# One run of context products per batch, a slot later, with two probability buffers and one FFN up unit moved by a step

## What was changed

Both halves of a batch's context products are issued together in step 1 of the next slot. For the last batch alone (no batch ahead) half 0 stays in step 4. Since the exponentials of batch b now run while the probabilities of b-1 are still needed, `probs` has two buffers, and ScalarE waits for the context products of batch b-2. The wait of TensorE for the turned context moves to the first half. The up unit 3 stands in k = 12 (step 4 of the odd slot) and no longer in k = 11. To make room, the raw FFN weights are loaded into the memory of `out_all`, which is written only later.

```diff
-UP_AT = {7: 0, 8: 1, 10: 2, 11: 3}
+UP_AT = {7: 0, 8: 1, 10: 2, 12: 3}
...
-        up_raw = sb("up_raw", [P, TT, HID])
-        down_raw = sb("down_raw", [P, HT, T])
...
-        probs = sb("probs", [P, NH, TT * T])
+        probs = [sb(f"probs{i}", [P, NH, TT * T]) for i in range(2)]
...
+        up_raw = out_all[:, 0:HT, :].rearrange("p (k a) t -> p k (a t)", k=TT)
+        down_raw = out_all[:, HT:2 * HT, :]
...
             def attend(b, r, half):
                 pe.wait_ge(exp_done, b * NH + (half + 1) * HALF)
                 if half == 0:
                     pe.wait_ge(v_done, b + 1)
+                    if not (isinstance(b, int) and b == 0):
+                        pe.wait_ge(context_turned, b)
...
-                                              v_ones[r][:, t, h, :], probs[:, h, t * T:(t + 1) * T],
+                                              v_ones[r][:, t, h, :], probs[r % 2][:, h, t * T:(t + 1) * T],
...
                     if h == 1 and before:
-                        attend(b - 1, (r - 1) % RING, 1)
+                        for half in range(2):
+                            attend(b - 1, (r - 1) % RING, half)
                     if h == 4:
-                        if before:
-
-                            pe.wait_ge(context_turned, b)
-                        attend(b, r, 0)
+                        if not ahead1:
+                            attend(b, r, 0)
...
-            def exps(b, h):
+            def exps(b, r, h):
                 act.wait_ge(exp_scored, b * NH + (h + 1))
-                if h % HALF == 0 and not (isinstance(b, int) and b == 0):
-
-                    act.wait_ge(attended, b * 2 + (h // HALF - 1))
-                nc.scalar.activation(probs[:, h, :], ps_exp[h % 2][:, :], ACT.Exp, scale=SCALE).then_inc(exp_done, 1)
+                if h % HALF == 0 and not (isinstance(b, int) and b < 2):
+
+                    act.wait_ge(attended, (b - 2) * 2 + (h // HALF + 1))
+                nc.scalar.activation(probs[r % 2][:, h, :], ps_exp[h % 2][:, :], ACT.Exp, scale=SCALE).then_inc(exp_done, 1)
```

More of the change, by code:

```diff
@@ L633, in slot @@
                 for h in steps:
-                    exps(b, h)
+                    exps(b, r, h)
                     if h == 3 and ahead1:
```

## What the kernel has to compute

```python
B, D, T, NH = 16, 128, 256, 8          # dk = 16, hidden 1024
xt = x.transpose(0, 2, 1)
q  = xt @ Wq.T                         # queries, keys and values are the same projection
s  = scale * einsum('bhqd,bhkd->bhqk', qh, qh)
logits = (s * mask_q + (1 - mask_q) * -1e30) * mask_k
ctx = einsum('bhqk,bhkd->bhqd', softmax(logits), qh)
o = (ctx @ Wo.T).transpose(0, 2, 1)
hidden = relu((o @ sign(up).T) * up_scale)
out = x + (hidden @ sign(down).T) * down_scale * output_scale
```

## Where the time went without the edit

| | |
|---|---|
| measured, three runs | 232.79, 234.17, 235.05 us (median 234.17) |
| profiled execution, its own time | 235.46 us |
| span in the trace | 233.8 us |
| TensorE matmuls busy | 196.9 us (84%) |
| VectorE busy | 168.7 us (72%) |
| ScalarE busy | 137.9 us (59%) |
| GpSimd busy | 71.8 us (31%) |
| chain that ended last | PE 59%, DVE 16%, DMA 10%, SP queue 6% |

### Profiler output for the unedited kernel

One profiled execution on the slowest core, in us unless ns is written; L12 is line 12 of the kernel. 1 busy time (PEld: TensorE's weight loads), 2 busy tenths in 40 slices (PEclk: granted clock), 3 DMA queues, 4 the chain that ended last, 5 costly groups with the idle time before them and its releaser, 6 DMA issues.

```text
span 233.8 us, 5527 instructions
## 1 busy us (share of the span) xinstructions
PE 196.9 (84%) x1734; PEld 148.3 (63%) x1734; DVE 168.7 (72%) x354; ACT 137.9 (59%) x311; POOL 71.8 (31%) x86
## 2 busy tenths in 40 slices
PE   0621898957699999999799979997999799999884
PEld 0500254634478877887588758875887588777774
DVE  7721865886637798779877987798779977843572
ACT  2200155946559478946794679476856785688050
POOL 4240001000344047405540474036412741245050
PEclk9999999988979999999999999999999999999999
DMA  5669564698715254526252535254525452010011
GB/s 140 208 170 219 133 185 125 192 301 250 188 39 140 79 140 126 142 80 181 79 137 79 147 114 137 79 137 123 137 79 137 123 137 79 1 48 0 3 45 46
DMA packets 28500, 28.66 MB, mean 123 GB/s; under 512 B 3410, under 2 KB 24582, under 8 KB 28486
## 3 DMA queue, kind: packets, MB, share of 16 engines
q1 hardware_dynamic: 27926, 26.66, 43.1%
q0 software_dynamic: 560, 1.84, 2.2%
HBM read 18.44 MB, written 9.91 MB: 121 GB/s over the span
## 4 chain that ended last, share of the span: by engine, by line
PE 59%; DVE 16%; DMA 10%; SPq 6%; issue 4%; ACT 4%; ACTq 0%; DVEq 0%
PE ps_ctx L450 12%; PE ps_down L476 11%; PE ps_exp L431 10%; PE ps_max L419 9%; DMA stack<-parts_dram 5%; DVE maxima L703 5%; PE ps_up L466 4%; PE ps_down L466 3%; DVE q_parts L695 3%; PE ps_up L399 2%; PE ps_turn L408 2%; SPq L203 2%; PE ps_turn L458 2%; DMA down_raw<-in_down_t 2%; DMA parts_dram<-q_parts 2%
## 5 line engine op out<-in xcount | busy, mean ns | idle before, releaser
L703 DVE TENSOR_REDUCE maxima<-ps_max 128x2 f32<-128x512 f32 x128 | 85.8, 682 | 37.0 <-PE ps_max L419 35.7
L613 ACT ACTIVATE probs<-ps_exp 128x512 f32<-128x512 f32 x128 | 75.6, 600 | 35.8 <-PE ps_exp L431 32.7
L419 PE MATMUL ps_max<-stack 97*128 97x256 bf16 x256 | 52.7, 290 | 11.5 <-DMA stack<-parts_dram 8.0
L431 PE MATMUL ps_exp<-stack 99*128 99x256 bf16 x256 | 52.0, 286 | 7.0 <-DMA stack<-neg_max_rows 4.4
L353 POOL TENSOR_TENSOR hid_lo<-hidden,hid_hi 128x512 fp32r<-128x512 f32 x29 | 37.0, 1277 | 37.3 <-ACT hid_hi L628 36.9
L419 PEld LDWEIGHTS ps_max<-stack 97*128 97x128 bf16 x256 | 25.0, 103 | 20.6 <-issue 9.8
L450 PE MATMUL ps_ctx<-probs,v_ones 128*32 128x256 f32 x512 | 36.6, 405 | 0.0
L431 PEld LDWEIGHTS ps_exp<-stack 99*128 99x128 bf16 x256 | 17.7, 100 | 24.0 <-issue 16.8
L476 PE MATMUL ps_down<-down_sign,hid_hi 128*128 128x256 f32 x112 | 30.9, 307 | 0.0
L476 PE MATMUL ps_down<-down_sign,hid_lo 128*128 128x256 f32 x112 | 28.1, 282 | 0.0
L360 POOL TENSOR_TENSOR out_all<-out_all,x_all (+1 forms) x7 | 8.9, 1271 | 59.1 <-DVE out_all L753 59.1
(11 more groups left out here) (70 smaller groups left out, 292.9 us busy)
## 6 DMA issues: line engine op xcount, KB each, us to landing
stack<-parts_dram SPq DMA_DIRECT2D x16, 384.0 KB
stack<-parts_dram SPq DMA_DIRECT2D x48, 128.0 KB
parts_dram<-q_parts SPq DMA_DIRECT2D x17, 192.0 KB, 2.1
parts_dram<-q_parts SPq DMA_DIRECT2D x17, 128.0 KB, 1.9
parts_dram<-q_parts SPq DMA_DIRECT2D x34, 64.0 KB, 1.8
out<-out_all POOLq DMA_DIRECT2D x7, 256.0 KB, 2.6
up_raw<-in_up_t SPq DMA_DIRECT2D x2, 512.0 KB, 3.4
down_raw<-in_down_t SPq DMA_DIRECT2D x2, 512.0 KB, 4.0
```

The lines of the kernel that those rows point to most:

```text
L419: mm = nc.tensor.matmul(ps_max[h % 2][:, t * T:(t + 1) * T], stack[r][0:K_MASKED, QUERY, h, t * P:(t + 1) * P], stack[r][0:K_MASKED, KEY, ...
L431: mm = nc.tensor.matmul(ps_exp[h % 2][:, t * T:(t + 1) * T], stack[r][0:K_ALL, KEY, h, t * P:(t + 1) * P], stack[r][0:K_ALL, QUERY, h, :], ...
L613: nc.scalar.activation(probs[:, h, :], ps_exp[h % 2][:, :], ACT.Exp, scale=SCALE).then_inc(exp_done, 1)
L703: nc.vector.reduce_max(maxima[:, h // HALF, h % HALF, :], ps_max[h % 2][:, :].rearrange("p (t k) -> p t k", t=TT), AX_X).then_inc(maxed, 1)
```

## Expected

TensorE was taken to bound most of each pair of slots, VectorE's chain of maxima its middle. Terms of 0.8 + 0.5 + 0.3 - 0.4 = 1.2 us per pair, 4 to 7 us in all, gave 238 us, range 232 to 243.

## On the chip

Change in run time: +3.8%.

The changed kernel takes 242.32 us (median of four runs, 240.54 to 243.95) against 233.85 us (four runs, 232.79 to 235.05) of the kernel before. The ratio is 1.0385, with a 95% interval of 1.0326 to 1.0444: 8.5 us slower. The profiled execution has a span of 242.3 us, against 233.8 us before.

A forecast was written before the change was run, and what follows sets the result against it.

The forecast's parts named there:

- The context run of step 4 was a cover: Odd slot, step 4: without this run, about 0.5 us of wait on the relu and 0.3 us at the turning.
- The wait of 1.06 us should grow by about 0.8.: Turning of the maxima, waiting on VectorE: its 1.06 us wait was to grow by about 0.8 us per pair.
- 0.2 us saved per batch.: One of two context runs per slot removed: 0.2 us saved per batch, 0.4 per pair, some 3 us in all.
- The start and the end change little.: Start of the kernel, bound by transfers, and its end: both were to change little.
- The sum: Whole kernel: 0.8 + 0.5 + 0.3 - 0.4 = 1.2 us per pair, 4 to 7 us over six pairs or less.
- The second buffer for the probabilities takes away no wait that shows.: Second buffer for the probabilities: it was to remove no visible wait, so no gain was counted.

## Looking back

### Why the prediction had the direction right and the size wrong

**The main cause.** The kernel became 8.5 us slower because its last up unit now stands in step 4 of the odd slot, right ahead of the query projection that needs the same PSUM bank. With the unit alone moved in the kernel before, the time was 240.37 against 233.27 us; with the unit alone put back in the changed kernel it was 234.91 us. The unit costs 7.1 us and the joined context products 1.6 us, 8.7 by their sum for the 8.5 measured. In each of five pairs TensorE stands 0.55 us at the projection until the relu has emptied the bank, and the projection then takes 0.69 us and not 0.43; giving the projection another bank cut the kernel's excess over the one before from 8.5 to 5.3 us, and the odd half (from the turning of the maxima in step 1 of an odd slot to the one in step 1 of the next) from 12.90 to 12.1 us, where it had been 11.5 us before the change.

**The context run of step 4 was a cover, and without it two waits appear in the odd slot.** Right. The prediction took 0.5 us for the wait on the relu and 0.3 us for the uncovered turning of the maxima, 0.8 us per pair. The idle times were 0.55 and 0.41 us, the second behind the copy of the values and not behind the maxima. What failed is the size of this term. It counted idle time alone, and slow starts added 0.65 us: 0.69 and not 0.43 us for the projection, 1.16 and not 0.95 us for the up unit, 0.22 and not 0.04 us for the turning. Not all of this is the effect of a stop: with the up unit moved alone it took the same 1.16 us with no idle time in front of it, right behind the turning. Saved in the odd half were 0.12 us in the context run and 0.11 us in the scores of step 5, which no longer stand behind the turning: 0.96 + 0.65 - 0.23 = 1.38 us, where the odd half grew by 1.39.

**"The wait of 1.06 us should grow by about 0.8."** In the even slot the turning of the maxima had waited so long for VectorE, and the prediction let the context products, now ahead of it, put VectorE further behind. This step failed, in sign. The wait was read as lag, but most of it was VectorE's split of the maxima held up by GpSimd's subtraction of the hidden units: one of its two instructions took 0.86 to 1.21 us and not 0.17 in four of five pairs. With GpSimd made to start behind the split, the kernel before fell from 233.27 to 230.07 us. The change shifted VectorE and GpSimd against each other by tenths of a microsecond, so that the split ran ahead of the subtraction in four pairs of five, where before it had done so in one. That is the work of the joined context products: with the products joined and the up unit in its old step, the five even halves (the other half of each pair of slots) summed to 58.9 us, with the up unit moved alone to 60.5 us, before to 60.6 us. They became 1.7 us shorter in all, where 0.8 us more for each was predicted. Nobody aimed at this gain; it was luck. With GpSimd held back in both kernels, the change cost the even half 0.18 us on average, with other meetings of the two engines left in both kernels, and the whole 10.5 us and not 8.5 (240.59 against 230.07 us).

**"0.2 us saved per batch."** This term, 0.4 us per pair for one context run less, failed in size. In the even slot the query projection of step 5 stood 5.83 us behind the turning of step 1 before and 5.81 us after: 0.02 us saved. The run itself gave 0.13 us (1.73 against 0.86 + 1.00 us), but the turning of step 4 that it no longer hides took 0.11 us or more back, and the scores behind that turning start as slowly (0.33 us) as behind a run.

**"The start and the end change little."** The start did not (79.29 against 79.07 us to the first pair). The end failed: 3.0 us more behind the last pair. The up unit moved alone made it 38.0 us, the joined products alone 38.2 us, against 36.5 us of before, so each gave half. In the last slot no scores for a batch ahead fill the steps. With the products joined alone, the run there took 1.86 us and not 1.00 in the chain of waits; with the up unit moved alone, ScalarE stood idle for 1.34 us until the unit, behind the products of step 4, was done. That these make up the two halves is read from the chains; no run tried the end by itself.

**The sum.** Predicted were 0.8 + 0.5 + 0.3 - 0.4 = 1.2 us per pair and 238 us. The five pairs grew by 5.3 us, that is 1.05 us per pair: close by luck, from errors that cancel (odd halves +1.39, even halves -0.34). The 3.0 us that the sum put at nothing are the end. The 242.3 us lie at the upper edge of the range.

**"The second buffer for the probabilities takes away no wait that shows."** No wait of ScalarE for the context products stood in the waits of the kernel before. The buffers were not tried alone; with them and the joined products the kernel was 1.6 us slower, so any gain of theirs is hidden in that.

**What stays open.** Whether the wait of the turning for the values can be had back. With the values a step earlier, and the projection in another bank, the turning waited 0.75 us for VectorE's split instead of 0.41 us for the values, and the kernel took 242.35 us in the fastest of four runs, against 239.37 us with the other bank alone.

### What to carry to other kernels

Ahead of moving a unit by a step, ask for its result's bank: who writes it next, and what work stands between. A unit whose relu takes 0.87 us and has 0.45 us of other work before the next writer costs about the difference in every turn of the loop (0.42 us by these two figures, 0.55 us measured), and the slow start behind it. Ask also what a run that seems to cost time hides behind it: the context run of step 4 hid the turning, and joining it to the other run saved 0.02 us in the even slot. And before a wait is put down to a busy engine, compare the instruction that ended it with its like elsewhere: 1.21 us where the same form takes 0.17 us is another engine's doing, and was had back here by an order between the two.

### What the runs showed of the hardware

An instruction of VectorE on 8 columns, with two inputs in SBUF, took 1.21 to 1.25 us when GpSimd's subtraction of 1.27 us had started 0.03 to 0.08 us before it, and 0.17 us when it started 0.09 us ahead. The same was seen on larger ones: VectorE's cast of 256 columns took 2.03 us beside GpSimd's masking and copying, and 0.28 us at its shortest. An 8-column instruction with a single SBUF input took 0.86 and 0.89 us beside that subtraction, and 0.17 us otherwise.

A matmul group can start slowly, behind a stop and also without one. The same projection took 0.43 us in a stream and 0.69 us behind a wait of 0.55 us. The same eight matmuls of an up unit took 0.95 us in a stream and 1.16 us behind the turning of the maxima, with 0.41 us of idle time in front of the turning or with none. The same two score matmuls took 0.24 us in a stream and 0.33 us behind a context run or a turning. All this was at a granted clock of 1.00 (2.4 GHz) in those stretches. The Trainium skill, "TensorE: Matmul & The Clock Gate", "Step-by-step: what each phase is for", says that in a stream the drain of one matmul overlaps the filling for the next, and that one standing alone cannot hide it. The projection's 0.26 us behind its wait can in part be of this kind; how much of them is drain and how much is loading of weights no run here shows.

The start differs between kernels and runs whatever their order: the first pair began at 75.2 to 79.7 us in the eight traces, and 79.29 us and 79.07 us in the two compared. The executions of one kernel also lie 0.5 to 3.7 us apart, so small changes are better read from the pairs than from the whole span.
